# All keys ahead of attention, the remaining queries by token block, and attention in groups of four units

**Trace summary.** How to read it: one execution, slowest core, us unless ns; L and a number is a source line. 1 busy time by engine, 2 the same in 40 slices (tenths; PEclk the granted TensorE clock), 3 DMA queues, 4 the chain that set the end, 5 groups by cost and what they waited for, 6 DMA issues and landing times.

```text
span 1136.0 us, 20156 instructions; the slowest of 8 cores (1109.2 to 1136.0 us)
## 1 busy us (share of the span) xinstructions
PE 914.9 (81%) x6272; PEld 316.3 (28%) x6272; DVE 552.2 (49%) x1074; ACT 645.1 (57%) x691; POOL 257.9 (23%) x351
## 2 busy tenths in 40 slices
PE   4899978866768953787899988699988789996395
PEld 3543322212222310222233322232322223332232
DVE  4646215235363542457525556833464842545725
ACT  3531343433443531767888887788895788881121
POOL 5314121122323440202030122031131112112132
PEclk9888766978888985899899999999999899998698
DMA  8932001002012127133021464122436204037341
GB/s 242 275 69 47 2 14 34 3 1 47 4 34 47 43 58 128 40 74 77 1 52 24 94 150 98 33 37 40 75 97 136 66 2 75 9 85 172 70 74 75
DMA packets 24139, 76.82 MB, mean 68 GB/s; under 512 B 5096, under 2 KB 9576, under 8 KB 19176
## 3 DMA queue, kind: packets, MB, share of 16 engines
q0 software_dynamic: 9072, 50.07, 23.9%
q1 hardware_dynamic: 14968, 25.46, 6.8%
HBM read 104.62 MB, written 8.39 MB: 99 GB/s over the span
## 4 chain that ended last, share of the span: by engine, by line
PE 59%; DVE 13%; issue 11%; DMA 6%; ACT 6%; POOL 3%; SPq 1%; DVEq 1%; POOLq 0%; ACTq 0%
PE psO L1079 9%; PE psL L1089 6%; PE psA L1056 5%; PE psF L950 4%; PE psG L1026 4%; PE psG L950 4%; ACT PB L612 4%; PE psF L1014 4%; PE psB L1056 4%; DMA out<-Y 2%; PE psG L1003 2%; PE psF L1003 2%; DVE BNS L639 2%; DVE TROT L706 2%; DVE RSP L840 2%
## 5 line engine op out<-in xcount | busy, mean ns | idle before, releaser
L612 ACT ACTIVATE PB<-psA,CVEC 128x1024 bf16<-128x1024 f32 x256 | 285.8, 1116 | 262.3 <-PE psA L1056 261.1
L612 ACT ACTIVATE PB<-psB,CVEC 128x1024 bf16<-128x1024 f32 x256 | 284.3, 1110 | 0.0
L1079 PE MATMUL psO<-PB,VT 128*64 128x512 bf16 x1024 | 169.4, 412 | 2.4 <-DVE OST L832 1.7
L486 POOL TENSOR_TENSOR EO<-TROT,TROT 128x512 bf16<-128x512 f32 x64 | 80.2, 1273 | 201.4 <-DVE TROT L706 201.3
L1056 PE MATMUL psB<-QT,KTT 64*128 64x512 bf16 x512 | 103.3, 398 | 22.9 <-ACT PB L612 22.8
L1056 PE MATMUL psA<-QT,KTT 64*128 64x512 bf16 x512 | 104.5, 404 | 5.4 <-ACT PB L612 4.4
L1089 PE MATMUL psL<-PB,ONES 128*32 128x256 bf16 x2048 | 107.4, 288 | 0.0
L832 DVE COPY OST<-psO 128x512 f32<-128x512 f32 x32 | 22.1, 690 | 144.4 <-PE psL L1089 144.4
L840 DVE COPY RSP<-RCP 32x256 f32<-32x256 f32 x256 | 77.9, 304 | 10.8 <-DVE RCP L835 0.5
L533 POOL TENSOR_TENSOR QT<-OST,RSP 128x512 bf16<-128x512 f32 x32 | 41.5, 1298 | 169.5 <-DVE RSP L840 169.5
L950 PE MATMUL psG<-XBF,WQK 128*128 128x512 bf16 x232 | 65.5, 417 | 14.1 <-DVE TROT L706 10.6
(11 more groups left out here) (204 smaller groups left out, 1132.5 us busy)
## 6 DMA issues: line engine op xcount, KB each, us to landing
XTL<-xres POOLq DMA_DIRECT2D x16, 512.0 KB, 14.3
WF<-wo POOLq DMA_DIRECT2D x8, 1024.0 KB, 12.6
WF<-wkf POOLq DMA_DIRECT2D x8, 1024.0 KB, 17.2
XRES<-xres SPq DMA_DIRECT2D x32, 256.0 KB, 4.1
WF<-wr POOLq DMA_DIRECT2D x8, 1024.0 KB, 9.6
WF<-wvf POOLq DMA_DIRECT2D x8, 1024.0 KB, 9.2
out<-Y SPq DMA_DIRECT2D x16, 512.0 KB, 2.8
TAB<-tab SPq DMA_DIRECT2D x4, 1024.0 KB, 20.5
```

The lines of the kernel that those rows point to most:

```text
L486: g.tensor_tensor(out=EO[it % 2][x][:], in0=TROT[2 * x][:], in1=TROT[2 * x + 1][:], op=op).then_inc(c_po, 1)
L612: s.activation(out=PB[u % 4][:], in_=SBANK[u % 2][:], func=AF.Exp, scale=f32(0.125), bias=CVEC[:, blk:blk + 1]).then_inc(f_exp, 1)
L1079: t.matmul(PSO[64 * hh:64 * hh + 64, :], VT[:, lo:lo + 64], PB[u % 4][:, 512 * hh:512 * hh + 512], start=(kc == 0), stop=(kc == NTC - 1), ...
```

**Timings so far.**

| | before |
|---|---|
| time, median of 3 | 1138.68 us |
| the profiled execution: time / span of the slowest core | 1137.66 / 1136.0 us |
| spans of the 8 cores | 1109.2 to 1136.0 us |
| granted TensorE clock, mean of the slowest core | 0.897 |
| TensorE busy | 914.9 us (81%) |
| ScalarE busy | 645.1 us (57%) |
| VectorE busy | 552.2 us (49%) |
| GpSimd busy | 257.9 us (23%) |
| exponentials L612, 512 in all | 570.1 us, 1.11 us each |

**Task.**

```python
xn = (x - mean(x)) / sqrt(var(x) + 1e-5) * gamma
q, k, v = xn @ Wq, *split(xn @ Wkv, 2)            # to 16 heads of 64
q, k = rotary(q) * 64 ** -0.5, rotary(k)
kt = einsum('bhnd,hde->bhne', k, W_bilinear)
attn = softmax(q @ kt.T) @ v
x = layernorm(x + attn @ Wo)
x_prev = shift(x, 1 token)
xr, xk = mu_r * x + (1 - mu_r) * x_prev, mu_k * x + (1 - mu_k) * x_prev
x = layernorm(x + sigmoid(xr @ W_r.T) * (square(relu(xk @ W_k.T)) @ W_v.T))
```

**Patch.** The plan puts all four quads of keys and the first query block's queries (20 items) into START; before it was one quad. The second half of the values goes from START and DURING into DURING alone, and the remaining queries follow by token block, each block with a norm round of its own (before: one round for all three). The rotation's temporaries TROT are double while START runs, and its squares are taken on ScalarE. TensorE takes four units as a group: two scores, other work, two more scores, then the products and then the sums of the four units of the group before; PB has eight buffers. The plan's rates are 2.75 and 2.95 products per unit (before 5.0 and 2.9), that of the transposes 1.0, and the feed-forward gap of 12 units is 3. ReLU is on VectorE instead of ScalarE. In the last query block some layer norm and token mixing work goes from VectorE to ScalarE and GpSimd. Buffers are laid out anew, with the output weights in buffers of their own.

```diff
...
+NPV = 4
...
 ITEMS = []
 for _qd in range(NQD):
     ITEMS += [("k", _qd, nt) for nt in range(NNT)] + [("q", _qd, 0)]
-for _qd in reversed(range(NQD)):
-    ITEMS += [("q", _qd, nt) for nt in range(1, NNT)]
+NIS = len(ITEMS)
+for _nt in range(1, NNT):
+    ITEMS += [("q", _qd, _nt) for _qd in range(NQD)]
 NI = len(ITEMS)
...
+    def guard(g):
+        return {2: [("sq", "k", 2 * g)],
+                5: [("n", "k", 2 * g), ("sq", "k", 2 * g + 1)],
+                8: [("n", "k", 2 * g + 1), ("sq", "q0", g)],
+                11: [("n", "q0", g)], 13: [("ch", g)]}
+
+    def row_guard(nt):
+        return {3: [("sq", "q", 2 * nt)], 4: [("n", "q", 2 * nt), ("sq", "q", 2 * nt + 1)],
+                6: [("n", "q", 2 * nt + 1)], 8: [("ch", NQD + nt - 1)]}
+
+    start += quad(0)
+    for g in range(1, NQD):
+        start += weave(quad(g), guard(g - 1))
+    first += weave([("v", tt, 1) for tt in range(NTC)], guard(NQD - 1))
+    for nt in range(1, NNT):
+        items = []
+        for qd in range(NQD):
+            it = ITEMS.index(("q", qd, nt))
+            items += [("e", it), ("o", it)]
+        first += weave(items, row_guard(nt - 1) if nt > 1 else {})
+    first += [("gap", 3.0), ("sq", "q", 6), ("gap", 1.0), ("n", "q", 6), ("sq", "q", 7),
+              ("gap", 1.0), ("n", "q", 7), ("ffn",), ("gap", 2.0), ("ch", NQD + 2)]
...
         jobs += [("gap", 3.0 * gaps), ("ln2", j), ("gap", 3.0 * gaps)]
         jobs += [("t", j, ch) for ch in range(NCH)]
-        jobs += [("gap", 12.0 * gaps)]
+        jobs += [("gap", 3.0 * gaps)]
...
-        first += [("until", 128.0 * (j + 1) + 8.0)] + ffn(j, 1)
+        first += [("until", 128.0 * (j + 1) + 10.0)] + ffn(j, 1)
...
-    return 5.0 if job[0] in ("v", "e", "o", "b", "n") else 2.9
+    if job[0] == "t":
+        return 1.0
+    return 2.75 if job[0] in ("v", "e", "o", "n") else 2.95
...
+    PB += [A(f"PB{i}", [128, 1024], BF16, offset=139264 + 2048 * (i - 4))
+           for i in range(4, 2 * NPV)]
...
+    WK = [A(f"WK{i}", [128, 2048], BF16, offset=131072 + 4096 * i) for i in range(2)]
...
+    WQ = [A(f"WQ{qd}", [128, 2048], BF16, offset=172032 + 4096 * qd) for qd in range(NQD)]
+    TROT = [[A(f"TROT0{i}", [128, 512], F32, offset=188416 + 2048 * i) for i in range(4)]]
...
+    TROT += [[A(f"TROT1{i}", [128, 512], F32, offset=32768 + 4096 * i + 1024)
+              for i in range(4)]]
...
+                elif kind == "sq" and job in ACT_SQUARES:
+                    _, what, n = job
                     i = INDEX[job]
-                    s.wait_ge(k_mm, i + 1)
-                    if i >= 2:
-                        s.wait_ge(k_sq, i - 1)
-                    s.activation(out=RELU[i % 2][:], in_=bank(job),
-                                 func=AF.Relu).then_inc(k_rl, 1)
+                    if i > 0:
+                        s.wait_ge(e_nm, i)
+                    for q, tile in enumerate(squared(s, what, n)):
+                        ins = s.activation(out=SQ[q][:], in_=tile, func=AF.Square)
+                    ins.then_inc(e_sq, 1)
...
-                if u >= 4:
-                    s.wait_ge(f_pv, u - 3)
-                s.activation(out=PB[u % 4][:], in_=SBANK[u % 2][:], func=AF.Exp,
+                if u >= 2 * NPV:
+                    s.wait_ge(f_pv, u - 2 * NPV + 1)
+                s.activation(out=PB[u % (2 * NPV)][:], in_=SBANK[u % 2][:], func=AF.Exp,
                              scale=f32(0.125), bias=CVEC[:, blk:blk + 1]).then_inc(f_exp, 1)
...
+            s.wait_ge(c_to, NIS)
+            for u in range(0, NU, NPV):
                 exponentials(u)
                 exponentials(u + 1)
                 for job in AT_GROUP[u]:
                     on(job)
+                for w in range(u + 2, u + NPV):
+                    exponentials(w)
...
+                    tr = TROT[it % 2 if it < NIS else 0]
+                    prev = it - 2 if it <= NIS else it - 1
                     for k, tab in ((0, 0), (3, 3)):
-                        if it > 0:
-                            v.wait_ge(c_po, 2 * it - 1 + k // 3)
-                        elif k == 0:
+                        if it == 0 and k == 0:
                             v.wait_ge(x_mm, 32)
-                        ins = v.tensor_tensor(out=TROT[k][:], in0=bank(job),
+                        elif prev >= 0:
+                            v.wait_ge(c_po, 2 * prev + 1 + k // 3)
+                        ins = v.tensor_tensor(out=tr[k][:], in0=bank(job),
...
+                elif kind == "k":
+                    _, j, dm = job
+                    i = INDEX[job]
+                    v.wait_ge(k_mm, i + 1)
+                    v.wait_ge(t_d, 16 * j + 16)
+                    if i >= 2:
+                        v.wait_ge(k_sq, i - 1)
+                    v.tensor_scalar(out=TMIX[i % 2][:], in0=bank(job), scalar1=0.0,
+                                    op0=ALU.max, scalar2=None).then_inc(k_rl, 1)
...
-            for u in range(0, NU + 2, 2):
+            for u in range(0, NU + NPV, NPV):
                 if u < NU:
                     qk(u)
                     qk(u + 1)
-                    while now is not None and now < u + 2:
+                    while now is not None and now < u + NPV:
                         now = next(other, None)
-                if u >= 2:
-                    pv(u - 2)
-                    pv(u - 1)
-                    sums(u - 2)
-                    sums(u - 1)
+                    for w in range(u + 2, u + NPV):
+                        qk(w)
+                if u >= NPV:
+                    for w in range(u - NPV, u):
+                        pv(w)
+                    for w in range(u - NPV, u):
+                        sums(w)
...
```

More of the change, by code:

```diff
@@ L62 @@
     ITEMS += [("k", _qd, nt) for nt in range(NNT)] + [("q", _qd, 0)]
-for _qd in reversed(range(NQD)):
-    ITEMS += [("q", _qd, nt) for nt in range(1, NNT)]
+NIS = len(ITEMS)
+for _nt in range(1, NNT):
+    ITEMS += [("q", _qd, _nt) for _qd in range(NQD)]
 NI = len(ITEMS)
[L67 to L72, removed]
-KEY_INDEX = {it: k for k, it in enumerate(i for i in range(NI) if ITEMS[i][0] == "k")}
+KEY_INDEX = {it: k for k, it in enumerate(i for i in range(NI) if ITEMS[i][0] == "k")}
+ROWS = {}
+_n = [0, 0]
+for _it in range(NI):
+    if ITEMS[_it][0] == "q":
+        _n[_it % 2] += 128
+        ROWS[_it] = tuple(_n)
+QUAD_ITEM = {qd: ITEMS.index(("q", qd, 0)) for qd in range(NQD)}
+LAST_ITEM = {nt: ITEMS.index(("q", NQD - 1, nt)) for nt in range(1, NNT)}
 def _make_plan():
@@ L164 @@
     _now = _advance(_now, _job)
-    GROUP[_job] = int(_now // 2) * 2
+    GROUP[_job] = int(_now // NPV) * NPV
     for _slots in STEPS.get(_job[0], ()):
-        GROUP[_job] = int(_now // 2) * 2
+        GROUP[_job] = int(_now // NPV) * NPV
         _now += _slots / _rate(_job)
 LATE = [job for job in DURING if GROUP[job] >= NU]
-AT_GROUP = {u: [] for u in range(0, NU, 2)}
+AT_GROUP = {u: [] for u in range(0, NU, NPV)}
 for _job in DURING:
@@ L254, in build_nc @@
[L254 to L259, removed]
+    SQ = [A(f"SQ{i}", [128, 512], BF16, offset=200704 + 1024 * i) for i in range(4)]
+    TROT += [[A(f"TROT1{i}", [128, 512], F32, offset=32768 + 4096 * i + 1024)
+              for i in range(4)]]
@@ new lines, in build_nc @@
+    WBB = [A(f"WBB{x}", [128, 512], BF16, offset=32768 + 4096 * 4 + 1024 + 1024 * x)
+           for x in range(2)]
+    WF = [A(f"WF{i}", [128, 4096], BF16, offset=8192 * i) for i in range(4)]
+    WO = [A(f"WO{h}", [128, 4096], BF16, offset=147456 + 8192 * h) for h in range(2)]
+    XK = A("XK", [128, 4096], BF16, offset=147456)
+    XR = A("XR", [128, 4096], BF16, offset=155648)
+    Y = A("Y", [128, 4096], F32, offset=163840)
+    YTB = [A(f"YTB{i}", [128, 520], F32, offset=180224 + 2080 * i) for i in range(2)]
@@ new lines, in build_nc @@
+    TMIX = [A(f"TMIX{i}", [128, 512], F32, offset=184384 + 2048 * i) for i in range(2)]
+    GATE = [A(f"GATE{i}", [128, 512], F32, offset=188480 + 2048 * i) for i in range(2)]
+    GV = [A(f"GV{i}", [128, 512], F32, offset=192576 + 2048 * i) for i in range(2)]
+    XRES = [A(f"XRES{i}", [128, 512], F32, offset=196672 + 2048 * i) for i in range(4)]
+    TM2 = [[A(f"TM2{i}{x}", [128, 512], F32, offset=131072 + 4096 * i + 2048 * x)
+            for x in range(2)] for i in range(2)]
+    OST = A("OST", [128, 512], F32, offset=204864)
@@ L303, in build_nc @@
     NRED = {g: INDEX[("n", "q0", g)] + 1 for g in range(NQD)}
-    NRED[NQD] = INDEX[("n", "q1", NPR - 1)] + 1
+    for nt in range(1, NNT):
+        NRED[NQD + nt - 1] = INDEX[("n", "q", 2 * nt + 1)] + 1
     with ExitStack() as st:
@@ L349, in build_nc, with wait_rows, squared @@
         block = st.enter_context(nc.Block())
[L351 to L357, removed]
+        def wait_rows(eng, it):
+            for i in range(2):
+                if ROWS[it][i] > 0:
+                    eng.wait_ge(s_rows[i], ROWS[it][i])
+        def squared(eng, what, n):
+            if what == "k":
```

(39 more changed lines are left out.)

215 lines of the change are left out of this document (113 added, 102 removed).

**After the run.** Change in run time: +1.5%.

The changed kernel takes 1156.38 us (median of 4 runs, 1151.63 to 1211.32) against 1137.43 us of the kernel before, run beside it. The ratio is 1.0147, with a 95% interval of 1.0103 to 1.0192: slower by 1.5%.

What follows compares the result with a forecast made beforehand. Waits around woven-in projections were taken to bound the kernel up to the 128th unit, then TensorE's work order. 1138 - 100 - 29 + 20 - 15 - 8 = 1006 us; predicted 1008 us, range 970 to 1058.

Steps and rivals of the forecast that it cites:

- The sum of 1006 us: Whole kernel: 1138 us less 100, 29, 15 and 8 us, plus 20 us, gives 1006 us.
- the wait at 400 us: Stretch from 400 us, 8 exponentials in 40 us: should mostly go, as norms are taken by token block.
- The wait for a score bank: Other 384 units: a group's second score product waits for the exponential before last, 0.2 us per group, 20 us more.
- Fewer changes of product kind: TensorE, other 384 units: five changes per four units instead of eight, 0.3 us per group, 29 us less.
- Attention begins near 180 us: Ahead of attention: moved key work costs TensorE 45 us, about 60 with rotations; start near 180 instead of 124 us.
- The first 128 units take 185 us: First 128 units: some 1.45 us per unit, ending near 370 us instead of 475, 100 us less.
- 15 us less waiting in the feed-forward parts and 8 us off the end: Feed-forward waits: slower transposes and ReLU on VectorE save perhaps 15 us; tail: less VectorE work saves 8 us.
- one strongest way to slower: 128 groups: ScalarE starves behind woven products, 0.9 us per group, 115 us; norms keep their stall; 1150 us; slower 0.02.

**Why the prediction was wrong.**

Forecast were 1008 us, with 970 to 1058 us as the range; measured were 1156 us.

The main cause of the outcome is the grouping of four units, the largest of three costs that were measured one at a time: 36 us for the grouping, 31 us for an order in the DMA-issuing engine, 25 us for loads issued ahead of a small store. The change puts all other work of four units between the first two scores and the second two, so pairs of scores lie 2.07 and 3.76 us apart in turn (medians of the trace), while the second score bank, where ScalarE was idle ahead of the pair, takes its next score 2.58 us after its last. TensorE loses 0.50 us in most groups: the second score came late in 106 of 128. With units in pairs again and all else as changed, the kernel took 1119.47 us, 1.7% faster than before the change. With products and sums kept in fours and only the distances made even, it took 1120.45 and 1122.98 us. They give back 36 and about 33 us, more than the 17 us (1.5%) by which the change is slower. The other two costs are larger than 17 us as well, and each of the three is uncertain by 6 to 9 us: their order is not settled, and with any one of them taken out the changed kernel is faster than the one before. The grouping is the only one that acts from the first unit to the last: at a clock of 1.00 it costs 3.0 us per 48 units (68.8 us against 65.8), 32 us for 512.

The steps, one by one:

- **The sum of 1006 us**, four savings against one small cost. The direction failed because the cost was mis-sized, one stall (the norm rounds) was left out of the sum, and another (the wait at 400 us) was taken to go and stayed.
- **The wait for a score bank, put at 0.2 us per group, 20 us in all, beside a saving of 29 us.** The mechanism was right, the size wrong: it measures 0.50 us per group, and the whole of grouping costs 36 us net of its saving, where 9 us net gain were forecast. The prediction did not work out the two distances. From the timeline of the kernel before, the short one is at most 0.54 us for scores, 1.10 for products and 0.66 for sums, 2.3 us; against 2.58 us that leaves 0.3 us to wait, near the 0.2 us of the sum. The 0.23 us that the group then saves on products and sums make the short distance 2.07 us and the wait 0.5 us. So the saving and the wait are not two terms: in this stretch TensorE waits for the bank, and what it saves there it waits longer.
- **Fewer changes of product kind, 0.3 us per group, 29 us.** The size was nearly right: eight products of four units take 0.98 us from start to start, where two lots of four took 1.10, and the sums 0.55 instead of 0.66, so 0.23 us and what one entry into the other work costs. The Trainium skill states in "TensorEngine Tiling (Array Packing)", section "Key Properties", that changing the tiling mode drains TensorE; by that rule fewer changes save time, and the trace agrees with about 0.12 us per change. But once the distances were even, three clean blocks (48 units at a clock of 1.00) took 65.1 us against 65.8 us in pairs, 0.06 us per group, and the total was no better. The time saved on TensorE went mostly into other waits: ahead of the scores it waited 41.1 us in the whole trace, against 21.0 in pairs.
- **Attention begins near 180 us.** It began at 205. The work was there as forecast, but TensorE ran dry for 10.5 and 11.3 us at two norm rounds, because the round's copies stood behind eight row writes in the DMA-issuing engine and VectorE takes its jobs in order. With the copies moved ahead of the row writes, attention began at 188.5 us and the whole took 1126.16 us, 31 us less. The other part is the clock: eight products took 2.10 us at a granted 0.81, not the 1.88 us that the sum took from a single row; for 192 products that is 5 us.
- **The first 128 units take 185 us.** They took 238. The rate of 1.45 us per unit (its own terms, 2.6 us and 2.5 to 2.9 us per four units, give 1.3 to 1.4) came near in the first 80 units, which took 1.6 us each; the last 48 took 2.3, with gaps of 18.4 and 16.9 us at the norm rounds of the query blocks. The change made one round into three, and VectorE stopped at each. Where the prediction saw a stall spread out, it was multiplied.
- **"The wait at 400 us should mostly go."** It moved and stayed: 30.6 us before unit 106 became 24.3 us before unit 136. Its cause was taken to be the norm round for all queries at once; half of it was the feed-forward weights. In the changed kernel a 0.3 KB store took 26.39 us just behind 4 MB of weight loads and 1 MB of residual loads. Issuing both after the round gave 1130.47 us, 25 us less, and issuing the weight loads of the kernel before after its round gave 1121.96 us, 12 us less. The Trainium skill, "DMA: Bandwidth & Descriptors", section "Issuing engines are not separate DMA queues", states that transfers of all issuing engines run on the same 16 DMA engines; the traces agree, as loads issued by GpSimd stretched a 32 KB row write issued by another engine from 1.85 to 17.5 us in the kernel before.
- **15 us less waiting in the feed-forward parts and 8 us off the end.** The end became 4.6 us longer (114.6 us against 110.0). What the slower transposes and the moved ReLU are worth alone was not measured.

The prediction named one strongest way to slower, with a chance of 0.02: ScalarE starves behind the woven work of four units, 0.9 us per group or 115 us, and the norms keep their stall, 1150 us in all. That figure is 6 us from the measured one and both of its parts showed, but not in these sizes: the grouping cost 36 us and not 115, through the late second score, and the larger part came from the norm copies and the loads. That the figures meet is in part luck.

With the three costs taken out together the kernel took 1069.79 us, 6.1% under the kernel before. So the move of the keys and the rounds by block, with the smaller parts of the change, did hold a gain; it was eaten by the spacing of the scores (36 us), the order in the DMA-issuing engine (31 us) and the loads (25 us). The remaining 62 us to the forecast were not traced to causes one by one. Most lie in the first 128 units, which still took 227 us and not 185; 17 and 10 us are gaps that stand there before units 124 and 84.

**What to carry to other kernels.**

When two buffers alternate between a producer and a slower consumer, as the score banks do here, grouping work can cost more than it saves if the starts are no longer evenly spaced: write down the distance from one pair of starts to the next before changing an order, and compare the shortest with the time in which a buffer comes free. A saving inside that shortest distance is worth nothing while the buffer sets it. A small transfer that an in-order engine waits for belongs ahead of everything that does not need to precede it, both in its own issuing engine and in time against bulk loads. Splitting one synchronising round into several can multiply its wait: here one gap of 30.6 us became three of 16.9 to 24.3 us.

**What the runs showed of the hardware.**

- **A small transfer is held up by bulk loads of another engine.** In the kernel before, a 32 KB row write took 17.5 us from issue to landing beside four weight loads of 1 MB issued by GpSimd, and 1.85 us with the loads issued later. In the kernel after, a 0.3 KB store took 26.39 us behind such loads and four residual loads of its own issuing engine, and 1.57 us with neither near; which of the two held it is not parted there, but the residual loads themselves took 13 to 27 us, and 3 to 4 us when no weight load was near.
- **The clock ahead of attention is 0.81 with TensorE busy without a gap.** The first line is the kernel after, busy 40.00 of 40 us, the second the kernel before with attention and feed-forward work mixed:

```profile
85.00:125.00 40.00, 40.00 (x167) 14.37 (x166) 22.32 (x36) 12.84 (x24) 21.66 (x19) 0.81 0.11 21
```

```profile
600.00:640.00 40.00, 39.88 (x319) 12.45 (x317) 18.71 (x36) 32.56 (x34) 3.66 (x4) 1.00 0.31 54
```

  So 1.00 is not granted wherever TensorE is busy, and projections moved ahead of attention cost 1 / 0.81 = 1.2 times their time at full clock. The Trainium skill states in "TensorE: Matmul & The Clock Gate", section "Part 1: The HAM clock gate", a peak-current limit at 13/16 of the clock once three cores of a die run dense products; the 0.81 of this stretch agrees.
- **Behind a wait of 10.5 us the clock was lower still:** 0.50, the lower level of 1.2 GHz, in the first 2 us behind it (146 to 148 us), and 0.53 in the next 3. The first eight products there took 3.22 us from start to start, 0.40 us for each of 512 columns; from 151 us on, at 0.81 again, eight took 2.10.
